# Tile order on VectorE and placement of the second batch's normalising between attention and feed forward

**Trace summary.** How to read it: one execution, slowest core, us unless ns; L and a number is a source line. 1 busy time by engine, 2 the same in 40 slices (tenths; PEclk the granted TensorE clock), 3 DMA queues, 4 the chain that set the end, 5 groups by cost and what they waited for, 6 DMA issues and landing times.

```text
span 466.5 us, 7508 instructions
## 1 busy us (share of the span) xinstructions
PE 413.1 (89%) x2874; PEld 231.3 (50%) x2874; DVE 296.8 (64%) x536; ACT 224.1 (48%) x285; POOL 167.8 (36%) x181
## 2 busy tenths in 40 slices
PE   0899979878999999998699869899999999999980
PEld 0677858633444444443354435455555545555550
DVE  5785795297898989894128978765454582232246
ACT  3377855205878787878522565222223542222212
POOL 3714298512243433334261583998500100000000
PEclk9999999955999999999989979999999999999996
DMA  7998723632121212110890013333000020000002
GB/s 267 404 420 309 292 67 128 207 107 70 36 71 38 69 38 70 37 37 11 306 286 10 0 46 91 89 92 91 22 0 0 1 83 9 0 1 0 2 0 90
DMA packets 32724, 45.47 MB, mean 97 GB/s; under 512 B 4272, under 2 KB 24752, under 8 KB 30768
## 3 DMA queue, kind: packets, MB, share of 16 engines
q1 hardware_dynamic: 32688, 44.99, 28.4%
HBM read 36.46 MB, written 8.39 MB: 96 GB/s over the span
## 4 chain that ended last, share of the span: by engine, by line
PE 36%; DVE 10%; ACT 2%; issue 1%; POOL 1%; POOLq 0%; DVEq 0%
PE down_ps L1061 11%; PE gate_ps L1084 11%; PE up_ps L1084 10%; PE down_ps L1021 3%; DVE stats L1273 1%; DVE hid L1295 1%; DVE hidL L1298 1%; ACT hidH L1170 1%; DVE stats L1232 1%; DVE home L1229 1%; DVE rtmp L132 1%; PE gate_ps L1012 1%; DVE home L1284 1%; DVE rtmp L131 1%; DVE rstd L133 1%
## 5 line engine op out<-in xcount | busy, mean ns | idle before, releaser
L884 DVE TENSOR_REDUCE mx<-pair 128x4 f32<-128x512 f32 (+2 forms) x96 | 97.1, 1044 | 12.7 <-PE pair L581 12.1
L725 ACT ACTIVATE raw<-pair,scale_e 128x1024 f32<-128x1024 f32 x80 | 88.7, 1114 | 29.1 <-PE pair L595 28.9
L474 POOL TENSOR_SCALAR_AFFINE_SELECT raw<-raw 128x512 f32<-128x512 f32 x64 | 39.8, 634 | 86.0 <-ACT raw L725 86.0
L1084 PE MATMUL gate_ps<-x2T,gate_t 128*128 128x512 f16 x256 | 62.5, 388 | 1.9 <-ACT x2T L1119 1.9
L1295 DVE SCALAR_TENSOR_TENSOR hid<-up_ps,us_n,silu 128x512 f32<-128x512 f32 x32 | 24.0, 751 | 61.8 <-PE up_ps L1084 61.8
L1084 PE MATMUL up_ps<-x2T,up_t 128*128 128x512 f16 x256 | 60.7, 380 | 0.0
L1061 PE MATMUL down_ps<-w_sb,hidH 128*128 128x512 f32 x128 | 56.3, 440 | 2.9 <-DVE hidL L1298 2.9
L617 PE MATMUL o_ps<-raw,above 128*32 128x256 f32 (+2 forms) x640 | 47.9, 393 | 4.5 <-POOL raw L474 4.3
L1170 ACT ACTIVATE hidH<-hid 128x512 fp32r<-128x512 f32 x32 | 20.2, 632 | 65.1 <-DVE hid L1295 65.1
L1061 PE MATMUL down_ps<-w_sb,hidL 128*128 128x512 f32 x128 | 51.0, 398 | 0.0
L1164 ACT ACTIVATE silu<-gate_ps,gs_n 128x512 f32<-128x512 f32 x32 | 21.9, 685 | 57.4 <-PE gate_ps L1084 57.4
(11 more groups left out here) (126 smaller groups left out, 561.3 us busy)
## 6 DMA issues: line engine op xcount, KB each, us to landing
u_raw<-in_upT SPq DMA_DIRECT2D x16, 256.0 KB, 3.2
d_raw<-in_downT SPq DMA_DIRECT2D x16, 256.0 KB, 2.9
home<-in_upT SPq DMA_DIRECT2D x3, 1024.0 KB, 20.9
home<-in_downT SPq DMA_DIRECT2D x3, 1024.0 KB, 6.7
w_sb<-q_parts SPq DMA_DIRECT2D x32, 96.0 KB, 2.4
w_sb<-k_parts SPq DMA_DIRECT2D x32, 96.0 KB, 2.5
v_sb<-in_x SPq DMA_DIRECT2D x8, 256.0 KB, 7.1
raw<-in_gateT SPq DMA_DIRECT2D x2, 1024.0 KB, 11.9
```

The lines of the kernel that those rows point to most:

```text
L474: pool.affine_select(out=tri, in_=tri, compare_op=ALU.is_ge, fill=0.0, base=0, pattern=[[0, GH], [1, P]], channel_multiplier=-1).then_inc( ...
L725: act.activation(probs[:, g % 2, u, :, :], bank_of("exp", g, u)[:, :, :], ACT.Exp, scale=scale_e[:, 0:1]).then_inc(a_exp, 1)
L884: dve.tensor_reduce(maxima[:, :, pairs[0]:pairs[-1] + 1, r], bank_of("max", n, u)[:, :, 0:len(pairs) * w].rearrange("p a (j t) -> p a j t" ...
L1084: mm = pe.matmul(banks[a][:, :], w[:, kt, bass.ds(ht * P, P)], x2T[:, part, kt, b * L:(b + 1) * L], start=kt == 0 and part == 0, stop=kt = ...
```

**Starting point.**

- median of three runs: 468.28 us (467.86 to 469.20)
- profiled execution, own time: 468.19 us
- its span: 466.5 us
- PE busy: 413.1 us (89%)
- DVE busy: 296.8 us (64%)
- ACT busy: 224.1 us (48%)
- POOL busy: 167.8 us (36%)
- share of the chain that ended last: PE, DVE, ACT, POOL: 36%, 10%, 2%, 1%

**Task.**

```python
x = x + _layernorm(attn(_layernorm(x)))     # causal attention, then out @ Wo.T + bo
x = x + _layernorm(ffn(_layernorm(x)))

def ffn(x):                                 # weights are sign(w) * (|w| > 0.7 mean|w|) * scale
    gate = _bitlinear(x, gate_w, gate_scale)
    up = _bitlinear(x, up_w, up_scale)
    return _bitlinear(silu(gate) * up, down_w, down_scale)
```

**Patch.** DVE's stages are no longer by pairs. `NEW` and `OLD` list the tiles that each of five stages takes for the first and the second measuring. Stage 2 has the first batch's last two tiles alone. Then DVE adds the bias to all four tiles of the second batch and copies x2T(1). Measuring and normalising of the second batch happen inside the first batch's feed forward: DVE in steps 1, 3, 5, 7 and 9, ACT in steps 4, 10 and 11. ACT's norm of tile 0 stands ahead of the copy of attnT for tile 7, that of tile 2 ahead of the copy of x2T(0), and POOL makes the low parts of tiles 4 and 5 in its step 14 instead of 2.

```diff
--- before.py
+++ after.py
@@ -907,7 +907,15 @@
 
         ph = ExitStack()
         with ph:
-            STAGES = TT // 2 + 1
+            NEW = ((0, 1), (2, 3), (), (4, 5, 6, 7), ())
+            OLD = ((), (0, 1), (2, 3), (), (4, 5, 6, 7))
+            STAGES = len(NEW)
+            def slot_of_old(p, i):
+                return len(NEW[p]) + i
             ds_n = sb("ds_n", [P, D], F32, ph)
             ident16 = sb("ident16", [P, P], F16, ph)
 
@@ -1121,18 +1129,20 @@
                 def norm_y(p):
 
                     act.wait_ge(c_r, p + 1)
-                    for i, t in enumerate(range(2 * p, 2 * p + 2)):
+                    for i, t in enumerate(NEW[p]):
                         act.activation(y1[:, t % LT, :], y1[:, t % LT, :], ACT.Identity, bias=nmr[:, p, i:i + 1],
                                        scale=rstd[:, p, i:i + 1]).then_inc(c_n1, 1)
 
-                def norm_x(p):
+                def norm_x(p, i0, i1):
 
                     act.wait_ge(c_r, p + 1)
-                    for i, t in enumerate(range(max(2 * p - 2, 0), 2 * p)):
+                    for i in range(i0, i1):
+                        t = OLD[p][i]
+                        j = slot_of_old(p, i)
 
                         wait(act, c_lo, t - 1)
-                        act.activation(x2[:, t % 2, :], xr[:, t, :], ACT.Identity, bias=nmr[:, p, 2 + i:3 + i],
-                                       scale=rstd[:, p, 2 + i:3 + i]).then_inc(c_n2, 1)
+                        act.activation(x2[:, t % 2, :], xr[:, t, :], ACT.Identity, bias=nmr[:, p, j:j + 1],
+                                       scale=rstd[:, p, j:j + 1]).then_inc(c_n2, 1)
                         act.wait_ge(c_n2, t + 1)
 
                         wait(act, c_xT, t - 3)
@@ -1145,17 +1155,17 @@
                 copy_attnT(LT + 1)
                 copy_attnT(LT + 2)
                 norm_y(1)
+                norm_x(1, 0, 1)
                 copy_attnT(LT + 3)
-                norm_x(1)
+                norm_x(1, 1, 2)
+                norm_x(2, 0, 1)
                 copy_x2T(0)
-                norm_x(2)
-                norm_y(2)
+                norm_x(2, 1, 2)
                 copy_x2T(2)
                 copy_x2T(3)
 
                 def step(b, n, ht, a, k):
                     if b == 0 and k == HT:
-                        norm_x(STAGES - 1)
                         copy_x2T(LT)
                         copy_x2T(LT + 2)
                     if ht is not None:
@@ -1168,9 +1178,10 @@
                         if b and k in (0, 1):
                             act.wait_ge(f_y, LT * b)
                         act.activation(hidH[:, a, :], hid[:, a, :], ACT.Copy).then_inc(f_hh, 1)
-                    if b == 0 and k == 1:
-                        norm_y(STAGES - 2)
-                        norm_x(STAGES - 2)
+                    if b == 0 and k == 4:
+                        norm_y(3)
+                    if b == 0 and k in (10, 11):
+                        norm_x(4, 2 * k - 20, 2 * k - 18)
                     if b and k == 1:
                         norm(0)
 
@@ -1210,31 +1221,36 @@
                     dve.wait_ge(c_xT, t + 1)
                     dve.tensor_copy(x2T[:, :, :, t * P:(t + 1) * P], turned_bank(t)).then_inc(c_x2T_dve, 1)
 
-                def norms(p):
-
-                    new = range(2 * p, min(2 * p + 2, TT))
-                    old = range(max(2 * p - 2, 0), 2 * p)
-                    for i, t in enumerate(new):
-                        dve.wait_ge(c_y, t + 1)
-
-                        wait(dve, c_x1, t - LT + 1)
-                        dve.tensor_tensor(y1[:, t % LT, :], y_ps[t % LT][:, :], bo_sb[:, :], ALU.add).then_inc(c_y1, 1)
-                    for i, t in enumerate(new):
+                def add_bias(t):
+                    dve.wait_ge(c_y, t + 1)
+                    wait(dve, c_x1, t - LT + 1)
+                    dve.tensor_tensor(y1[:, t % LT, :], y_ps[t % LT][:, :], bo_sb[:, :], ALU.add).then_inc(c_y1, 1)
+                def measure_y(p):
+                    for i, t in enumerate(NEW[p]):
                         dve.wait_ge(c_y1, t + 1)
                         mark(dve.bn_stats(stats[:, p, i, :], y1[:, t % LT, :]))
-                    if p == 3:
-                        copy_x2T(1)
-                    for t in old:
+                def add_x(p):
+                    for t in OLD[p]:
+                        dve.wait_ge(c_x, 16)
                         dve.wait_ge(c_n1, t + 1)
                         dve.tensor_tensor(xr[:, t, :], xr[:, t, :], y1[:, t % LT, :], ALU.add).then_inc(c_x1, 1)
-                    for i, t in enumerate(old):
+                def measure_x(p):
+                    for i, t in enumerate(OLD[p]):
                         dve.wait_ge(c_x1, t + 1)
-                        mark(dve.bn_stats(stats[:, p, 2 + i, :], xr[:, t, :]))
-                    slots = slice(0 if new else 2, 4 if old else 2)
+                        mark(dve.bn_stats(stats[:, p, slot_of_old(p, i), :], xr[:, t, :]))
+                def aggregates(p):
                     settle()
-                    for i in range(slots.start, slots.stop):
+                    for i in range(len(NEW[p]) + len(OLD[p])):
                         mark(dve.bn_aggr(mv[:, p, i, :], stats[:, p, i, :]))
                     settle()
+                def roots(p):
+                    slots = slice(0, len(NEW[p]) + len(OLD[p]))
                     rsqrt_steps(dve, link, mv[:, p, slots, 1], rstd[:, p, slots], rtmp[:, :, slots])
                     dve.scalar_tensor_tensor(out=nmr[:, p, slots], in0=mv[:, p, slots, 0], scalar=-1.0, in1=rstd[:, p, slots],
                                              op0=ALU.mult, op1=ALU.mult).then_inc(c_r, 1)
@@ -1254,9 +1270,17 @@
                     dve.scalar_tensor_tensor(out=down_t[:, h, :], in0=d_raw[:, h % RD, :], scalar=nthr[:, 2:3],
                                              in1=d_above[:, h % RA, :], op0=ALU.is_lt, op1=ALU.subtract).then_inc(d_tern, 1)
 
-                dve.wait_ge(c_x, 16)
-                for p in range(STAGES - 1):
-                    norms(p)
+                for p in range(3):
+                    for t in NEW[p]:
+                        add_bias(t)
+                    measure_y(p)
+                    add_x(p)
+                    measure_x(p)
+                    aggregates(p)
+                    roots(p)
+                for t in NEW[3]:
+                    add_bias(t)
+                copy_x2T(1)
 
                 def scale(b):
 
@@ -1305,7 +1329,17 @@
                     if b and k == 0:
                         statistics(0)
                     if b == 0 and k == 1:
-                        norms(STAGES - 1)
+                        measure_y(3)
+                        aggregates(3)
+                    if b == 0 and k == 3:
+                        roots(3)
+                    if b == 0 and k == 5:
+                        add_x(4)
+                    if b == 0 and k == 7:
+                        measure_x(4)
+                        aggregates(4)
+                    if b == 0 and k == 9:
+                        roots(4)
                     if b and k == 1:
                         add(0)
 
@@ -1364,7 +1398,7 @@
                     down_above(h)
                     if h + 1 < HT:
                         up_above(h + 1)
-                    if h == 2:
+                    if h == HT - 2:
                         x2_low(4)
                         x2_low(5)
                 x2_low(6)
```

**Effect.** Change in run time: -0.46%.

The kernel after took 467.00 us (median of 22 runs, 464.74 to 469.73), the kernel before 468.73 us in the 22 runs beside it (466.77 to 472.84). The ratio is 0.9954, 95% interval 0.9934 to 0.9973: about 2.2 us faster by this ratio (468.73 x 0.0046), with an interval of 1.3 to 3.1 us; the two medians are 1.73 us apart. The profiled execution took 466.35 us with a span of 464.6 us, where that of before had 466.5 us.

What follows compares the result with a forecast made beforehand. TensorE was taken to bound the kernel, except for a gap, a stall and a short wait between batches. Gains of 1.0, 1.67 and 0.7 less 0.8 gave 2.6 us off 468.28: 465.7 us, range 463.8 to 467.5.

Steps and rivals of the forecast that it cites:

- The stall of 1.67 us goes: First feed forward, between second and third hidden tiles: TensorE's wait behind DVE's whole last norm stage disappears, 1.67 us gained.
- New small waits of 0.8 us around steps 8 to 11: First batch's feed forward: DVE's lateness builds to about 4 us over steps 1 to 10, costing TensorE 0.8 us.
- an idle time of 1.21 us per step: DVE in a steady feed forward step: idles only 1.21 us, so lateness from the added pieces builds up.
- Roughly 3 us are absorbed: First batch's feed forward: the old stall shows roughly 3 us of DVE's lateness absorbed before TensorE waits.
- The gap ahead of the feed forward shrinks by 1.0 us: Turn from attention to feed forward: first gate product starts near 272.65 instead of 273.67, 1.0 us gained.
- 0.7 us between the batches: Turn between batches: last two tiles normalised ahead, so most of the 0.83 us wait goes, 0.7 us gained.
- The strongest way to slower: ScalarE's norms in steps 10 and 11 delay the silu; TensorE stalls 5 us within steps 8 to 14, time near 469.9.

**Why the prediction was right as a sum, and wrong in three of its terms.**

What made the kernel faster is, in the main, the end of one stall. In the first feed forward TensorE waited 1.67 us for hidL behind an unbroken piece of VectorE work of 6.6 us (two adds, two bn_stats, a root chain) between the second and the third hidden tile. The change cuts the second batch's VectorE work into five pieces, two steps apart, and the wait is gone. Cutting only that old piece in two, with nothing else of the change, gave 467.03 us, ratio 0.9958 (0.9935 to 0.9981), where the whole change gave 0.9954 (0.9934 to 0.9973). Putting the new pieces together into two gave 472.71 us, ratio 1.0083, with waits of 1.87 and 3.24 us. In the profiled executions the end of the stall is worth 1.84 us, counted from start to start of TensorE's products. Two smaller waits for GpSimd, of 0.39 and 0.30 us, went as well and are worth 0.48 us each, and the gap ahead of the feed forward with its slow products took back 0.72 us: 2.08 us in all.

Point by point (the forecast was 465.7 us from 468.28, 2.6 us less; measured was 467.00 us against 468.73, by the ratio about 2.2 us less):

- The stall of 1.67 us goes: right. It was worth slightly more, 1.84 us, in the whole change and where it was taken away alone.
- New small waits of 0.8 us around steps 8 to 11, as VectorE would get about 4 us late: wrong, there was none. The forecast took an idle time of 1.21 us per step from a step in which VectorE's ternary was stretched (1.17 us instead of 0.74); undisturbed steps of the kernel before show 1.89 us. Five pieces of 2.8 to 3.3 us, every second step, then never add up. The largest lateness of hid in the kernel after is 2.15 us, in step 6. (Lateness is hid's start minus the start of that step's up product minus 1.93 us, which is what it is where VectorE waited for TensorE.)
- Roughly 3 us are absorbed: right. Lateness minus wait is 4.65 - 1.67 = 2.98 us in the stall of the kernel before, and 4.90 - 1.87 = 3.03 us and 6.27 - 3.24 = 3.03 us in the two stalls of the kernel with its pieces put together. A lateness of 2.62 us, with only the old piece cut in two, caused no wait.
- The gap ahead of the feed forward shrinks by 1.0 us: wrong, this is the step that failed. It grew, from 6.88 to 7.30 us counted from tile 1's turning, and from the first gate product to the second it took 5.60 us instead of 5.30, with more of it at 1.2 GHz. The forecast saw that GpSimd limits tile 2 and that a norm of 1.50 us leaves ScalarE, but took it that tile 3 follows at once. Nor do its rows give 1.0 us: tile 3's turning ended at 272.55 (271.52 + 1.03) and the last copy began at about 272.6, so the norm of 1.50 us did not hold that copy, and tiles 2 and 3 coming 0.45 us earlier make the product 0.45 us earlier. The change also puts tile 2's norm ahead of the copy of x2T(0), and that copy of 1.01 us ahead of tile 3's norm. VectorE's root chain ended only 0.7 us earlier (266.64 against 267.36), not 2 us: two adds and two bn_stats left the stage (2.4 us), but its first add then waited 0.95 us for the norm of y, and GpSimd's operations stretched the chain. ScalarE's high part of tile 3 came at 269.79 where it had been 269.60. With the copy behind that norm the gap is 6.31 us, which shows the copy as the cause; with GpSimd's early ternary moved behind the low parts it is 6.44 us, so that ternary was the other thing that held tile 3.
- 0.7 us between the batches: wrong in the wait it named, and too large. Normalising tiles 6 and 7 ahead takes away the wait of 0.30 us for GpSimd, which is worth 0.48 us from start to start. The 0.83 us ahead of the second batch's first product stays: it ends with VectorE's copy of tile 7 (at 364.36 us, the product starts at 364.46), and the kernel turns that tile behind the last down product, whenever it was normalised.
- In front of the gap the forecast had no term, and 0.48 us came. ScalarE's norm of tile 0, put ahead of the copy of attnT for tile 7, ends TensorE's wait of 0.39 us for GpSimd's low part of tile 0. From the projection of tile 6 to that turning it takes 3.50 to 3.51 us in the four kernels with this order, and 3.98 and 3.99 us in the two without it; no run has the order alone.
- The strongest way to slower, with ScalarE's norms in steps 10 and 11 delaying the silu: it did not come. ScalarE's norms do push the silu of step 11 to 337.05, and VectorE's hid waits for it until 337.81, but that is a lateness of 1.18 us only, and TensorE didn't wait.

So it was in part luck that the time came near the forecast. The gap was 1.72 us worse than forecast (0.72 us lost for 1.0 us gained) and the turn between the batches 0.22 us worse. Against that stand a charge of 0.8 us that was not due, 0.48 us that no term foresaw, and 0.17 us more from the stall.

**What to carry to other kernels.**

When work is put into the steps of another engine's pipeline, what counts is the longest unbroken piece against the room ahead of the consumer, and the room can be read from one existing stall (lateness minus wait, 3.0 us here). A waiting row names one engine, but look at every copy that the wait needs: the one that ended last was another's. Take the idle time per step from undisturbed steps, and look whether it recovers between two pieces. When a copy and a norm change places in one engine's order, follow the last tile through every engine once more: a shorter chain on VectorE was lost to a 1.01 us copy on ScalarE.

**What the runs showed of the hardware.**

TensorE's granted clock falls to 1.2 GHz in the gap ahead of the feed forward in every run. Windows of the kernel after (length, busy times, PEclk as a share of 2.4 GHz, then the DMA share and its GB/s):

```profile
267.00:273.60 6.60, 1.83 (x20) 1.22 (x16) 2.63 (x5) 5.20 (x7) 5.89 (x6) 0.83 0.28 79
273.60:277.00 3.40, 3.14 (x8) 1.20 (x9) 0.00 (x0) 1.49 (x2) 3.40 (x3) 0.50 0.03 5
277.00:282.00 5.00, 5.00 (x22) 2.11 (x20) 1.65 (x2) 1.93 (x3) 5.00 (x4) 0.88 0.00 0
282.00:292.00 10.00, 10.00 (x46) 5.69 (x45) 8.54 (x17) 2.02 (x4) 8.43 (x6) 1.00 0.36 105
```

An earlier start of the first gate product did not bring an earlier return to 2.4 GHz by the same amount. In the kernel after, that product came 7.30 us behind tile 1's turning, and the second gate product 5.60 us behind it. With GpSimd's early ternary put behind the low parts of tiles 2 and 3 the two were 6.44 and 5.78 us, and with the copy of x2T(0) put behind tile 3's norm 6.31 and 6.10 us. So 0.18 and 0.50 us of the 0.86 and 0.99 us won in the gap were given back to the lower level. That is no rule by the gap's length: the kernel before had 6.88 and 5.30 us. The Trainium skill, TensorE: Matmul & The Clock Gate, section "What's actually happening", names these two levels as the states of a busy and an idle TensorE; the traces agree with the levels (0.50 and 1.00).

VectorE's small operations of 0.16 us were held by GpSimd's. In the kernel after, on DVE and on POOL:

```profile
263.42 1.00 DVE L133 SCALAR_TENSOR_TENSOR rstd<-rtmp,rstd 128x2 f32<-128x2 f32 x1
264.46 0.63 DVE L131 TENSOR_TENSOR rtmp<-rstd,rtmp 128x2 f32<-128x2 f32 x1
265.12 0.16 DVE L132 SCALAR_TENSOR_TENSOR rtmp<-rtmp,rstd 128x2 f32<-128x2 f32 x1
```

```profile
263.25 1.16 POOL L1388 TENSOR_TENSOR xh<-v_sb,xh 128x512 f16<-128x512 f32 x1 [0.69 <-ACT xh L1149]
264.39 1.56 POOL L1360 TENSOR_SCALAR below<-d_raw,nthr 128x512 bf16<-128x512 f32 x1
```

The first of VectorE's ends at 264.42, when GpSimd's tensor_tensor ends (264.41). The second ends at 265.09, 0.70 us after GpSimd's tensor_scalar began, which itself runs to 265.95, and the third is at full speed under it. nmr ends at 266.64, 0.70 us after GpSimd's next one began at 265.94. In the kernel before, one of the chain's operations ended at 266.37, again 0.70 us after a tensor_scalar of GpSimd began (265.67). With GpSimd's early ternary moved behind the low parts the second and the nmr took 0.16 us again. The Trainium skill, SBUF — State Buffer, section "SBUF: two separate sides", has VectorE and GpSimd share a pair of ports as an exclusive lock: when VectorE's instruction has two SBUF inputs and GpSimd's reads SBUF, the one that starts first gets the pair for the whole instruction, and the other blocks fully. The traces agree for GpSimd's two-input operation; for its one-input operation VectorE was held for 0.70 us of 1.56 us only, and there the measurement decides.
